# Two attentions as one run of units, with the four-bit feed-forward and the causal inputs of each chunk beside the units of the next

## What was changed

The two attentions become one run of 32 units. Each chunk's feed-forward, normalisations, causal projections, rotary embedding and stacking are split into small parts and put at fixed steps of the units of the chunk that follows; those of the last chunk stand beside the first causal units. Their matmuls write the score banks between two steps ("turns"), and ScalarE copies the result out; the down product uses a ring bank. The quantiser moves from VectorE to GpSimd, with eleven operations that round by additions of large constants; VectorE keeps the block maxima. SiLU is made from a hyperbolic tangent, and the normalisation's root from a logarithm and an exponential.

```diff
-    units = [(c, g) for c in range(NC) for g in range(NG)]
-    tiles_of = lambda c: TC * (c + 1) if causal else NT
+    units = [(A, c, g) for A in range(2) for c in range(NC) for g in range(NG)]
+    tiles_of = lambda u: TC * (units[u][1] + 1) if units[u][0] else NT
...
+    base = [first_step[unit_of_chunk(c + 1)] for c in range(NC)]
+    stretch = lambda c, r: r if c < NC - 1 else r * 9 // 8
+    step_of = lambda c, r: base[c] + stretch(c, r)
+    W_TOP, W_TURN, W_OUT = 3, 20, 21
+    SQUARE, SUM_SQ, ROOT = 5, 6, 7
+    TOP_X, TURN_X, TOP_H, DOWN = 10, 16, 27, 45
+    GATES = (18, 20, 22, 24)
+    TURN_H = (42, 43)
+    SQUARE_1, SUM_SQ_1, ROOT_1 = 47, 48, 49
+    TURN_Y, MAKE_Q, MAKE_K, MAKE_V = 52, 54, 55, 57
...
+                def stack_chunk(c):
+                    cols = slice(c * CH, (c + 1) * CH)
+                    e.wait_ge(s.rot_p, 8 * (c + 1))
...
+                tables_after = {max(u for u in range(NU) if first_step[u] <= step_of(c, 48)): c for c in range(NC)}
+                stack_after = {min(u for u in range(NU) if first_step[u] >= step_of(c, 62)): c for c in range(NC)}
...
+            @block.gpsimd
...
+                def quantize(k, out, src, n):
+                    wide = lambda ap: ap[:, 0:n // QB].unsqueeze(2).to_broadcast([P, n // QB, QB])
+                    ratio, near, far = [x[:, 0:n] for x in scratch]
+                    e.wait_ge(s.q_v, 3 * (k + 1))
+                    link(e.tensor_scalar(inverse[:, 0:n // QB], inverse[:, 0:n // QB], BELOW, None, ALU.mult), s.q_p)
+                    link(e.tensor_tensor(blocks(ratio), blocks(src), wide(inverse), ALU.mult), s.q_p)
+                    link(e.tensor_scalar(near, ratio, CLAMP, -CLAMP, ALU.min, ALU.max), s.q_p)
+                    link(e.tensor_scalar(near, near, HALVES, HALVES, ALU.add, ALU.subtract), s.q_p)
+                    link(e.tensor_scalar(far, ratio, SPLIT, None, ALU.mult), s.q_p)
+                    link(e.tensor_tensor(ratio, far, ratio, ALU.subtract), s.q_p)
+                    link(e.tensor_tensor(far, far, ratio, ALU.subtract), s.q_p)
+                    link(e.tensor_scalar(ratio, far, CLAMP, -CLAMP, ALU.min, ALU.max), s.q_p)
+                    link(e.tensor_tensor(far, far, ratio, ALU.subtract), s.q_p)
+                    link(e.tensor_tensor(far, far, near, ALU.add), s.q_p)
+                    link(e.tensor_tensor(blocks(out), blocks(far), wide(scale), ALU.mult), s.q_p)
...
+                for c in range(NC):
+                    centre(2 * c)
+                    normalise(2 * c)
+                    if c:
+                        e.wait_ge(s.stored, 48 * c)
+                    quantize(2 * c + 1, flat(xn[:, :, :]), flat(xn[:, :, :]), CH)
+                    for i in range(TC):
+                        gated(c, i)
+                    quantize(2 * c + 2, hidden, hidden, FN)
+                    centre(2 * c + 1)
+                    normalise(2 * c + 1)
+                    rotate(c)
...
+                def score_pair(use):
+
+                    if before[use] is not None:
+                        e.wait_ge(s.exp_done, before[use] + 1)
+                    return 2 * pair_of[use]
...
+                def gate(bank, c, i):
+                    e.wait_ge(s.exp_done, place["x", c, 0] + 1)
+                    for j in range(2):
+                        mm = e.matmul(ps[:, bank + j, 0:FI], xT[:, i * P:(i + 1) * P], wT[:, j, 0:FI], start=True, stop=True)
+                    mm.then_inc(s.st_ready, 1)
...
+                def take_gate(bank, c, i):
+                    if c or i:
+                        e.wait_ge(s.up_p, 3 * (TC * c + i))
+                    e.activation(tanh[:, :], ps[:, bank, 0:FI], ACT.Tanh, scale=0.5)
+                    e.copy(gate_up[:, :, :], ps[:, bank:bank + 2, 0:FI]).then_inc(s.exp_done, 1)
...
-            attention(nc, t, "a0_", d, False)
-            fp4_feed_forward(nc, t, a)
-            attention_inputs(nc, t, "a1_", d, [a["L1_attn_Wq"], a["L1_attn_Wk"], a["L1_attn_Wv"]], a["L1_attn_Wo"], True)
-            attention(nc, t, "a1_", d, True)
+            attentions(nc, t, a, d)
```

More of the change, by code:

```diff
@@ L200, in _, with linker, link, attentions @@
                 e.memset(t.V[:, :, :], 1.0).then_inc(s.v_set, 1)
-def attention(nc, t, prefix, d, causal):
-    units = [(c, g) for c in range(NC) for g in range(NG)]
-    tiles_of = lambda c: TC * (c + 1) if causal else NT
-    blocks_of = lambda c: c + 1 if causal else KB
+FI = 352
+KT = -(-FI // P)
+KL = FI - (KT - 1) * P
+QB = 16
+SCALE_MIN = 1e-12
+WN = 2 * KT * P + FI
+FN = TC * FI
+CLAMP = 1.0
+HALVES = 1.5 * 2.0 ** 22
+SPLIT = 2.0 ** 22 + 1.0
+BELOW = 1.0 - 2.0 ** -24
+QUANT_OPS = 11
+LOG_EXP = "natural_log_exp_and_others"
+TANH_EXP = "exp_and_others"
+def linker(e):
+    counts = {}
+    def link(ins, sem):
+        counts[sem] = counts.get(sem, 0) + 1
+        ins.then_inc(sem, 1)
+        e.wait_ge(sem, counts[sem])
+    return link
+def attentions(nc, t, a, d):
+    units = [(A, c, g) for A in range(2) for c in range(NC) for g in range(NG)]
+    NU = len(units)
+    tiles_of = lambda u: TC * (units[u][1] + 1) if units[u][0] else NT
+    blocks_of = lambda u: units[u][1] + 1 if units[u][0] else KB
+    chunk_of = lambda u: NC * units[u][0] + units[u][1]
     def max_blocks(u):
-        c, g = units[u]
+        A, c, g = units[u]
         out = []
@@ L219, in max_blocks @@
             for i in range(G // 2):
-                for b in range(blocks_of(c)):
+                for b in range(blocks_of(u)):
                     for odd in range(2):
-                        last = causal and b == c
+                        last = A == 1 and b == c
                         out.append((qt, 2 * i + odd, b, P * (qt + 1) if last else CH, last))
         return out
-    first_max = [0]
     first_step = [0]
[L228 to L234, removed]
+    for u in range(NU):
+        first_step.append(first_step[-1] + tiles_of(u))
+    STEPS = first_step[-1]
+    plan = [[] for _ in range(STEPS)]
     start = []
     completes = {}
-    for u in range(1, len(units)):
+    for u in range(1, NU):
         blocks = list(enumerate(max_blocks(u)))
@@ new lines, in attentions @@
+    TURN_Y, MAKE_Q, MAKE_K, MAKE_V = 52, 54, 55, 57
+    turn_table = {W_TURN: [("w", 0, 0)], W_OUT: [("w", 0, 1)]}
+    for c in range(NC):
+        for r, turn in [(TURN_X, ("x", c, 0)), (TURN_Y, ("y", c, 0)), (MAKE_Q, ("qk", c, 0)), (MAKE_K, ("qk", c, 1)),
+                        (MAKE_V, ("v", c, 0))] + [(r, ("gate", c, i)) for i, r in enumerate(GATES)] \
+                + [(r, ("h", c, i)) for i, r in enumerate(TURN_H)]:
+            turn_table.setdefault(step_of(c, r), []).append(turn)
@@ L252, in attention @@
+    turns_at = lambda n: turn_table.get(n, [])
+    place, pair_of, before, newest = {}, {}, {}, {}
+    for n in range(STEPS):
+        for p, use in [(0, ("exp", n, 0)), (1, ("exp", n, 1))] + [(i % 2, x) for i, x in enumerate(turns_at(n))]:
+            place[use], pair_of[use], before[use] = len(place), p, newest.get(p)
+            newest[p] = place[use]
     with ExitStack() as ctx:
-        s = semaphores(ctx, nc, prefix, "stack_k0 stack_k1 stack_q0 stack_q1 stack_q2 stack_q3 scored reduced nmax split mrow_even mrow_odd st_ready exp_done pv_done os_done "
-                       "onorm rcp oT")
+        s = semaphores(ctx, nc, "a_", "stack_k0 stack_k1 stack_q0 stack_q1 stack_q2 stack_q3 scored reduced nmax split "
+                       "mrow_even mrow_odd st_ready exp_done pv_done os_done onorm rcp oT clear w_load a_load tab stored "
+                       "stack1_0 stack1_1 stack1_2 stack1_3 ones1 ln_v ln_p ln_a q_v q_p up_p f_add rot_p wrot")
@@ L313, in _ @@
+                stack_after = {min(u for u in range(NU) if first_step[u] >= step_of(c, 62)): c for c in range(NC)}
+                for u, (A, c, g) in enumerate(units):
                     e.wait_ge(s.split, 2 * u + 2)
@@ L375, in first_column @@
                 def first_column(u, kt):
-                    c = units[u][0]
-                    return P * (kt - TC * c) if causal and kt >= TC * c else 0
+                    A, c, g = units[u]
+                    return P * (kt - TC * c) if A and kt >= TC * c else 0
                 def values(u, kt, half):
-                    c, g = units[u]
+                    A, c, g = units[u]
                     n = first_step[u] + kt
                     whole = kt == 0
-                    a = first_column(u, kt) if whole else max(first_column(u, kt), half * (CH // 2))
@@ L384, in values @@
-                    b = CH if whole else (half + 1) * (CH // 2)
+                    lo = first_column(u, kt) if whole else max(first_column(u, kt), half * (CH // 2))
+                    hi = CH if whole else (half + 1) * (CH // 2)
                     if half == 0:
-                        e.wait_ge(s.exp_done, 2 * n + 2)
+                        e.wait_ge(s.exp_done, place["exp", n, 1] + 1)
                         if kt == 0 and u:
```

(127 more changed lines are left out.)

487 lines of the change are left out of this document (233 added, 254 removed).

## What the kernel has to compute

```python
def fp4_quant_dequant(x):                      # blocks of 16 of the last dimension
    scale = jnp.maximum(jnp.max(jnp.abs(xb), -1, keepdims=True) / 6.0, 1e-12)
    xn = xb / scale
    idx = jnp.searchsorted(_MID, jnp.abs(xn))  # _MID 0.25 0.75 1.25 1.75 2.5 3.5 5
    return _GRID[idx] * jnp.sign(xn) * scale   # _GRID 0 0.5 1 1.5 2 3 4 6
h = silu(fp4_linear(x, w_gate)) * fp4_linear(x, w_up)   # 128 -> 352
ffn = fp4_linear(h, w_down)                             # 352 -> 128
# attention: x @ Wqkv, rotary embedding of q and k, softmax(q k / sqrt(8)) v, @ Wo
# causal attention: the same, with the keys after the query masked
```

## Where the time went without the edit

| what | us |
|---|---|
| median time of three runs | 3,524.96 |
| span of the profiled execution | 3,533.3 |
| TensorE busy | 2,984.3 (84%) |
| VectorE busy | 2,833.4 (80%) |
| ScalarE busy | 2,143.3 (61%) |
| GpSimd busy | 1,067.1 (30%) |
| first operation of the feed-forward | at 794.9 |
| first operation of the causal inputs | at 971.1 |
| first matmul of the causal attention | at 1,038.4 |
| first row maxima of the causal attention sent by DMA | at 1,070.5 |
| GpSimd product of 128x1024 elements, two lines of the last layers | 1.90 and 2.37 each |

### Profiler output for the unedited kernel

How to read it: one execution, slowest core, us unless ns; L and a number is a source line. 1 busy time by engine, 2 the same in 40 slices (tenths; PEclk the granted TensorE clock), 3 DMA queues, 4 the chain that set the end, 5 groups by cost and what they waited for, 6 DMA issues and landing times. The chain is left out here.

```text
span 3533.3 us, 72660 instructions
## 1 busy us (share of the span) xinstructions
PE 2984.3 (84%) x28573; PEld 1636.0 (46%) x28669; DVE 2833.4 (80%) x4100; ACT 2143.3 (61%) x3243; POOL 1067.1 (30%) x614
## 2 busy tenths in 40 slices
PE   3999999982438999995898899989889988988998
PEld 1233333331322333332566466556646655664764
DVE  5999999957743677782898699789869978987996
ACT  2477777772121445564677577567757756775774
POOL 0000000000000000002666366456636645663661
PEclk7799999996665789897999999999999999999999
DMA  3100000000030000001111011111101111111110
GB/s 107 43 2 1 2 1 2 2 1 6 0 110 26 1 1 1 1 2 53 37 38 51 25 37 38 38 38 37 51 25 38 37 38 38 37 51 30 32 37 25
DMA packets 57088, 100.96 MB, mean 29 GB/s; under 512 B 20183, under 2 KB 38549, under 8 KB 55317
## 3 DMA queue, kind: packets, MB, share of 16 engines
q1 hardware_dynamic: 56740, 96.18, 9.2%
HBM read 38.22 MB, written 7.34 MB: 13 GB/s over the span
## 5 line engine op out<-in xcount | busy, mean ns | idle before, releaser
L471 DVE TENSOR_REDUCE a_part<-ps 128x1 f32<-128x512 f32 (+3 forms) x1664 | 995.1, 654 | 215.6 <-PE ps L343 201.4
L452 ACT ACTIVATE a_Pb<-ps 128x1024 f32<-128x1024 f32 (+3 forms) x832 | 767.9, 974 | 485.6 <-PE ps L417 482.6
L1034 PE MATMUL ps<-l_w_qkv,l_XS 128*128 128x512 f32 x1152 | 563.0, 623 | 117.1 <-DVE l_qn L1409 81.7
L343 PE MATMUL ps<-a_KS,a_QS 48*128 48x512 bf16 (+3 forms) x1664 | 509.0, 403 | 68.3 <-DMA a_QS<-pieces 32.0
L393 PE MATMUL ps<-a_Pb,V 128*32 128x256 f32 (+2 forms) x6144 | 448.2, 407 | 0.9 <-ACT a_Pb L452 0.9
L972 POOL TENSOR_TENSOR l_sine<-l_qn,l_tab 128x512 f32<-128x512 f32 x192 | 343.6, 1789 | 250.6 <-DVE l_qn L1409 242.9
L1034 PEld LDWEIGHTS ps<-l_w_qkv,l_XS 128*128 128x128 f32 x1152 | 206.5, 193 | 346.5 <-issue 149.2
L417 PE MATMUL ps<-a_QS,a_KS 50*128 50x512 bf16 (+3 forms) x1664 | 326.4, 382 | 17.0 <-ACT a_Pb L452 14.6
L1396 DVE TENSOR_REDUCE l_bounded<-l_square 128x8 f32<-128x512 f32 x384 | 252.2, 678 | 107.7 <-ACT l_square L1245 92.4
L996 POOL TENSOR_TENSOR l_weights<-l_weights,l_rcp 128x1024 f32<-128x1024 f32 x96 | 182.7, 1903 | 486.0 <-DVE l_rcp L1446 486.0
L343 PEld LDWEIGHTS ps<-a_KS,a_QS 48*128 48x128 bf16 x1664 | 125.8, 95 | 427.7 <-DVE a_part L471 323.0
(11 more groups left out here) (183 smaller groups left out, 4551.9 us busy)
## 6 DMA issues: line engine op xcount, KB each, us to landing
l_V_earlier<-l_V SPq DMA_DIRECT2D x96, 384.0 KB, 3.5
l_V_earlier<-l_V SPq DMA_DIRECT2D x96, 128.0 KB, 3.4
l_w_qkv<-in_L_ffn_Wqkv_dram SPq DMA_DIRECT2D x6, 1536.0 KB, 8.3
pieces<-a_piece SPq DMA_DIRECT2D x12, 512.0 KB, 2.6
a_QS<-pieces SPq DMA_DIRECT2D x96, 64.0 KB
a_KS<-pieces SPq DMA_DIRECT2D x24, 192.0 KB
l_w_o<-in_L_ffn_Wo_dram SPq DMA_DIRECT2D x6, 512.0 KB, 4.0
a_cos<-in_c_cos_dram SPq DMA_DIRECT2D x2, 1024.0 KB, 5.0
```

The source lines that it names most:

```text
L343: mm = e.matmul(bank[:, 0:width], QS[rows, c, pair, qt * P:(qt + 1) * P], KS[rows, pair, b * CH:b * CH + width], start=not masked, stop=Tr ...
L452: e.activation(Pb[:, n % 2, 2 * p:2 * p + 2, a:CH], ps[:, 2 * p:2 * p + 2, a:CH], ACT.Exp)\
L471: e.tensor_reduce(part[:, u % 2, column(h, qt), b:b + 1], bank[:, 0:width], AX.X, ALU.max)\
L1034: e.matmul(ps[:, (V_BANK[T] if i == 2 else 0) + b, :], XS[:, T * P:(T + 1) * P], w_qkv[:, at:at + CH], start=True, stop=True).then_inc(s.v ...
```

## Timing with the edit

The edit saved 3.5% of the run time.

The changed kernel takes 3,411.98 us, the median of four runs (3,382.28 to 3,419.53), beside 3,525.12 us for the kernel before on the same chip; the ratio of the two is 0.9651, with a 95% interval of 0.9603 to 0.9700. It is faster, as forecast, but by less: the median lies 7 us above the upper end of the range. The four runs spread over 37 us, with a mean granted clock of 0.942 in the shortest and 0.926 in the longest, so differences of a few us between single profiles are not resolved. The profiled execution has a span of 3,405.0 us, 128.3 us less than that of before.

What follows compares the result with a forecast made beforehand. VectorE and TensorE were taken as nearly full in the full attention, followed by a 275 us seam. 275 + 50 - 150 - 15 is 160, taken as 190 for hidden turns: 3335 us, 8 in 10 between 3260 and 3405.

Steps and rivals of the forecast that it cites:

- forecast of 190 us: Whole kernel: 275 us of seam and 50 of clock gained, 150 and 15 given back, 160, taken as 190.
- 30 us of slack: Work beside the units: some turns would hide in the slack, so the gain was taken as 190 us instead of 160.
- the last chunk's work: Beside the first causal units: one of four chunks costing some 150 us together, with 15 us added for SyncE.
- 275 us of seam leave the path: Between the attentions: the stretch from 795 to 1,070 us, feed-forward and causal inputs, leaves the path, 275 us.
- begin at a high clock and gain 50 us: First causal units: TensorE stays at work, so its 137 us at 0.71 shrink by about 30, with neighbours about 50.
- 28 us a chunk in turns and 8 us on VectorE, some 150 us for four: Work beside the units: eleven turns about 28 us, VectorE's maxima, means and sums about 8; four chunks with weights some 150.
- SyncE's stacking of the last inputs by DMA costs 15 us: First causal units: the last input chunk's stacking sits ahead of these short units, adding 15 us.
- GpSimd just keeps up: Quantiser on GpSimd: eleven operations on 1,408 elements take 33 us, in 15 steps, 41 us.
- the case that it takes twice as long: Quantiser on GpSimd: each quantisation holds TensorE some 25 us longer, rotation and tables run late, time about 3,560 us.

## Looking back

### Why the direction was right and the gain too small

The cause of the measured gain is the seam: before, feed-forward and causal inputs stood alone between the attentions, and they no longer do. With the run of units kept and all the work beside it left out, the profiled execution takes 3,232.0 us instead of 3,533.3: taking the seam away is worth 301 us. The work beside the units takes 173 us of that back, and the changed kernel stands at 3,405.0 us in its profile. The forecast of 190 us had 325 us gained and 135 given back. Against that, 301 us were gained and 172 given back in the two attentions. The seam itself had been put 16 us too low (275 for 291) and what the clock would add 40 too high (50 for about 10). On the side of the costs, 30 us of slack were not there, and the last chunk's work cost 69 us where about 53 had been forecast. The median of the runs then lies 7 us above the forecast range.

Point by point. (Causal chunk 0 is the first 512 queries of the causal attention, chunk 1 the next; a turn is a set of matmuls of the moved work that borrows a pair of score banks between two steps.)

- That 275 us of seam leave the path: right, and a little low. With nothing beside the units, the stretch from the last full unit to the end of causal chunk 0 took 100 us instead of 391, 291 us less.
- That the causal units, reached without a pause, begin at a high clock and gain 50 us: wrong, and this is the step that failed. The granted clock fell 6 us after the last full unit, at 898 us, although the profile shows TensorE busy without a break, and was 0.53 in the first causal chunk. The chunk's units take 25.1, 29.5 and 24.0 us after the first, to a tenth of a microsecond what they took before the change. With nothing beside the units the chunk has the same low clock (0.56, 100 us), and only the chunks behind it gain, 8 and 4 us; with the causal mask's own matmuls left out as well it takes 53.0 us, and its clock is 1.00 in a stretch of 21 us near its start. So the low clock came with what the causal units ask of TensorE, and not from the seam ahead of them. The trace of before had shown it: from 1,070 to 1,179 us, in the first causal chunk, TensorE was busy 101.91 of 109 us at 0.50.
- That the work beside the units costs 28 us a chunk in turns and 8 us on VectorE, some 150 us for four: nearly right for the full attention, too low behind it. In the full attention it cost 103 us for three chunks and the weights. The 33 turns there took 42.9 us of matmuls and 33.1 us of TensorE's waits for ScalarE's copies, 2.3 us a turn where 2.5 had been forecast. VectorE's operations alone brought back 27 us of the 103; the other 76 are the size of the turns' two terms, though these leave out the down products and the weights, so the split is not exact. With ScalarE's copy of each gate turn made three times, TensorE's wait behind such a turn grew from 1.19 to 2.5 us (16 us for the twelve) and the full part by 23 us, so the hold is real.
- The last chunk's work, which stands beside the causal units, cost 69 us and not a fourth of 150 (with SyncE's 15, about 53). It pays twice: once for itself, and once because the clock comes back later and falls again. With nothing beside the units the clock rose at 883 us, before chunk 0 had ended. In the changed kernel it rose at 1,007 us, 11 us into chunk 1, fell again at 1,031 and at 1,055 us and stayed low until 1,137 us. One unit that contains no turn took 42.4 us at a clock of 0.50, against 30.4 us at 0.84 with nothing beside the units, with the same matmuls. Chunk 1 lost 50 us in all, at a clock of 0.64 instead of 0.92. The low level lasted 117 of its 162 us, against 17 of 112. A score product of 512 columns took 620 ns at the low level and 391 in the full attention, so 100 us more at that level are about 37 of the 50 us (an estimate). Why the clock stays low longer there was not separated: turns and VectorE's operations both stand before it, and VectorE's operations alone already took it from 0.92 to 0.82.
- That SyncE's stacking of the last inputs by DMA costs 15 us at the first causal units: not seen; they take within 4 us what they take with no stacking, and none of TensorE's waits in the causal part is for a DMA.
- That GpSimd just keeps up: right, and so the case that it takes twice as long did not come up. The quantisation of 1,408 columns took 30.6 us (386.41 to 417.02), 33 were forecast, and TensorE waited for GpSimd nowhere in the full attention.
- That 30 us of the turns would hide in slack: not borne out; TensorE stood still behind each of the 33 turns, and the full attention cost 103 us where three fourths of 150 are 112.

The sum with the measured terms: 301 - 103 - 69 = 129 us, against 128.3 between the two profiles, where 190 had been forecast.

The Trainium skill (TensorE: Matmul & The Clock Gate, Part 1: The HAM clock gate) describes the clock as halved when TensorE has been idle and released by activity. The seam of before fits that (57.9 us busy in 175, clock 0.64). The causal chunk does not, by the profile: its second unit has TensorE busy 25.00 of 25 us at 0.50. Busy time counts a matmul from its start to a modelled end, so it does not show how much of the array works, and what brought the clock down stays open. What the measurement decides is that a busy engine in the profile is no promise of the high clock.

### What to carry to other kernels

Taking a stage off the path is worth its whole stretch, less what its work costs each engine that is already full. Where the work borrows a buffer of the main loop, price the turn as matmuls plus the copy that hands the buffer back, since the main loop stands for both. Take the clock of the stages behind from a row of those stages themselves. Here the first causal chunk had run at 0.50 before the change too, with TensorE busy 101.91 of 109 us, so a pause less could not be counted on to raise it. Do not book a higher clock just because a pause goes away.

### What was unexpected of the hardware

- The clock fell under work that the profile shows as continuous: TensorE busy 25.00 of 25 us at 0.50 in a causal unit with mask products, and 1.00 in 21 us near the start of the same chunk without them, though TensorE was then busy only 17.29 us of 21.
- Making the causal diagonal's score matmuls longer (those of 128 to 384 columns raised to 512) did not bring it back: the first causal chunk then ran at 0.51, and at 0.52 with nothing beside the units.
- On GpSimd the kind of operation sets the time more than the number of inputs. On the same 1,408 columns a clamp (L453) took 1.36 us, a product with a constant (L450) 2.8 times as long, and an addition with a subtraction (L449) 3.6 times as long, longer than a sum of two tensors (L455):

```profile
391.05 4.96 POOL L449 TENSOR_SCALAR a_work<-a_work 128x1408 f32<-128x1408 f32 x1
396.10 3.77 POOL L450 TENSOR_SCALAR a_work<-a_work 128x1408 f32<-128x1408 f32 x1
...
406.47 1.36 POOL L453 TENSOR_SCALAR a_work<-a_work 128x1408 f32<-128x1408 f32 x1
...
411.18 3.17 POOL L455 TENSOR_TENSOR a_work<-a_work 128x1408 f32<-128x1408 f32 x1
```

- VectorE's maxima from PSUM were not slowed by GpSimd beside them: 683 ns in a chunk of the full attention with GpSimd busy 70 of 198 us, and 683 ns with GpSimd idle. The Trainium skill (GPSIMD Engine Reference, 1. Specifications) names contention of the two for SBUF in VectorE's two-port modes and with two SBUF inputs; these maxima have one input, in PSUM, and the trace agrees.
